# A layer norm folded into the feed-forward product, other functions for the roots, and the causal mask on VectorE

**Trace summary.** How to read it: one execution, slowest core, us unless ns; L and a number is a source line. 1 busy time by engine, 2 the same in 40 slices (tenths; PEclk the granted TensorE clock), 3 DMA queues, 4 the chain that set the end, 5 groups by cost and what they waited for, 6 DMA issues and landing times.

```text
span 1145.2 us, 30133 instructions
## 1 busy us (share of the span) xinstructions
PE 1110.6 (97%) x11994; PEld 828.5 (72%) x11994; DVE 902.3 (79%) x2488; ACT 771.2 (67%) x1100; POOL 635.5 (55%) x347
## 2 busy tenths in 40 slices
PE   7899999999999999999999999999999999999987
PEld 5467677776867777686777768677776877778666
DVE  6677778777787878778787877878788787778896
ACT  5866576666767666776766767676676767667752
POOL 3455664565646456564655646465464656546562
PEclk8999999999999999999999999999999999999999
DMA  5387678787987878889787988979787786968962
GB/s 189 75 147 130 118 130 164 123 160 130 155 138 134 156 131 155 134 151 142 132 161 123 155 138 151 142 128 162 125 152 140 153 138 127 141 132 137 167 124 80
DMA packets 582507, 159.42 MB, mean 139 GB/s; under 512 B 574048, under 2 KB 580320, under 8 KB 582368
## 3 DMA queue, kind: packets, MB, share of 16 engines
q1 hardware_dynamic: 582368, 157.49, 78.1%
HBM read 12.71 MB, written 2.10 MB: 13 GB/s over the span
## 4 chain that ended last, share of the span: by engine, by line
PE 92%; DVE 4%; ACT 2%; issue 1%; DMA 0%; POOL 0%; DVEq 0%; ACTq 0%
PE m_ps L488 14%; PE s_ps L609 10%; PE s_ps L611 10%; PE s_ps L610 10%; PE z_ps L559 7%; PE z_ps L560 7%; PE z_ps L561 7%; PE m_ps L499 7%; PE o_ps L561 3%; PE o_ps L560 3%; PE o_ps L559 3%; PE z_ps L624 1%; PE s_ps L615 1%; PE z_ps L626 1%; PE z_ps L625 1%; PE o_ps L624 1%
## 5 line engine op out<-in xcount | busy, mean ns | idle before, releaser
L454 POOL TENSOR_TENSOR p_lo<-prob,p_hi 128x1280 f16<-128x1280 f32 (+15 forms) x256 | 573.2, 2255 | 459.8 <-ACT p_hi L739 459.8
L750 ACT ACTIVATE prob<-s_ps,exp_bias,c_score 128x1280 f32<-128x1280 f32 (+15 forms) x256 | 322.9, 1261 | 80.2 <-DVE exp_bias L929 80.2
L559 PE MATMUL z_ps<-pt_hi,v_hi 128*128 128x128 f16 x1600 | 281.1, 219 | 1.5 <-DVE acc L938 1.5
L561 PE MATMUL z_ps<-pt_hi,v_lo 128*128 128x128 f16 x1600 | 281.1, 219 | 0.0
L560 PE MATMUL z_ps<-pt_lo,v_hi 128*128 128x128 f16 x1600 | 281.1, 219 | 0.0
L739 ACT CAST p_hi<-prob 128x1280 f16<-128x1280 f32 (+15 forms) x256 | 279.6, 1092 | 1.7
L609 PE MATMUL s_ps<-k_hi,q_hi 128*128 128x512 f16 (+3 forms) x640 | 222.2, 347 | 2.0 <-issue 2.0
L610 PE MATMUL s_ps<-k_lo,q_hi 128*128 128x512 f16 (+3 forms) x640 | 222.1, 347 | 0.0
L611 PE MATMUL s_ps<-k_hi,q_lo 128*128 128x512 f16 (+3 forms) x640 | 219.6, 347 | 0.0
L923 DVE TENSOR_REDUCE neg_max<-s_ps 128x1 f32<-128x640 f32 (+7 forms) x256 | 192.4, 751 | 16.9 <-PE s_ps L615 13.0
L921 DVE TENSOR_REDUCE neg_max_half<-s_ps 128x1 f32<-128x1024 f32 x128 | 156.3, 1221 | 25.3 <-PE s_ps L611 23.4
(11 more groups left out here) (162 smaller groups left out, 2145.4 us busy)
## 6 DMA issues: line engine op xcount, KB each, us to landing
w_raw<-in_weights SPq DMA_DIRECT2D x16, 512.0 KB, 4.3
pt_hi<-p_hi SPq DMA_TRANSPOSE x256, 3.8
pt_lo<-p_lo SPq DMA_TRANSPOSE x256, 3.7
acc<-in_L_attn_x SPq DMA_DIRECT2D x4, 512.0 KB, 6.4
f_raw<-in_L_ffn_factors SPq DMA_DIRECT2D x1, 2048.0 KB, 9.1
out_x<-f_raw SPq DMA_DIRECT2D x16, 128.0 KB, 2.0
bias_row<-in_L_ffn_bias SPq DMA_DIRECT2D x1, 128.0 KB, 9.1
```

The costliest lines, as they stand in the source:

```text
L454: nc.gpsimd.tensor_tensor(out=p_lo[:, p_place(k), columns(k)], in0=prob[:, p_place(k), columns(k)], in1=p_hi[:, p_place(k), columns(k)], o ...
L559: mm(z_bank(k), v_hi[:, hp, b, :], pt_hi[:, pt, b0 + b, :], start=(b == 0), stop=False)
L561: last = mm(z_bank(k), v_lo[:, hp, b, :], pt_hi[:, pt, b0 + b, :], start=False, stop=(b == n - 1))
L750: nc.scalar.activation(prob[:, p_place(k), columns(k)], s_ps[:, :, :].rearrange("p b n -> p (b n)")[:, b0 * BANK:b0 * BANK + w], ACT.Exp, ...
```

**Timings so far.**

| what | us |
|---|---|
| median of three runs | 1147.34 (1146.84 to 1147.49) |
| time of the profiled execution | 1146.95 |
| its span | 1145.2 |
| PE busy | 1110.6 |
| DVE busy | 902.3 |
| ACT busy | 771.2 |
| POOL busy | 635.5 |
| row maximum on DVE: first 1024 columns, 128 tiles | 156.3 (1.221 each) |
| row maximum on DVE: the rest, 256 tiles (eight widths) | 192.4 (0.751 each) |
| ACT idle until DVE's exp_bias, in total | 80.2 |
| PE busy from 1070 to 1100 | 25.08 |
| small steps of the last chain: statistics, aggregate | 0.44, 0.18 |
| root on ACT; each of four Newton steps | 0.21; 0.17 |
| copy of a transposed row; feed-forward product; result | 0.38; 0.86 to 1.13; 0.42 |

**Task.**

```python
def _layernorm(x, axis=-1, eps=1e-05):
    m = jnp.mean(x, axis=axis, keepdims=True)
    v = jnp.var(x, axis=axis, keepdims=True)
    return (x - m) / jnp.sqrt(v + eps)
...
        scores = jnp.einsum('biph,biqh->biqp', k, q)
        mask = jnp.tril(jnp.ones((pos, pos), dtype=x.dtype))
        masked = scores * mask - jnp.float32(10000000000.0) * (1.0 - mask)
        attn = jax.nn.softmax(masked / jnp.sqrt(jnp.float32(d_head)), axis=-1)
        z = jnp.einsum('biqp,biph->biqh', attn, v)
        out = jnp.einsum('df,bqf->bqd', W_O, z_flat)
...
        mixed = jnp.einsum('btd,rde->bte', x, factors)
        mixed = mixed / math.sqrt(rank) + bias
...
    x = x + _L0_attn_ref(_layernorm(x, axis=-1), L0_attn_W_K, L0_attn_W_Q, L0_attn_W_V, L0_attn_W_O)
    x = x + _L0_ffn_ref(_layernorm(x, axis=-1), L0_ffn_factors, L0_ffn_bias)
```

**Change tried.** Three things. The mask product is dropped from the scores; VectorE adds an fp32 mask to the last 128 columns with an operation that also yields their maximum, and takes the maxima left and right of them by themselves. The second layer norm has no normalising pass: once, in the last head, the column means are taken out of the summed factors ("centre"), the rows are transposed as they are, and the result is scaled by each row's reciprocal root. Its groups are pairs of tiles, and single tiles at the end; Newton steps run on GpSimd but for the last tile, and fifteen rows of the feed-forward are placed in the slots instead of eleven. Reciprocal roots come from Ln and Exp, whose function set is loaded once.

```diff
-    LN2_PART = 4
-    LN2_LAG = LAG_OUT + LN2_PART - 1
-    FFN_LAG = LN2_LAG + 2
+    LN2_GROUPS = [(i, i + 2) for i in range(0, QT - 2, 2)] + [(QT - 2, QT - 1), (QT - 1, QT)]
+    FFN_LAG = LAG_OUT + 1
     FFN_IN_SLOTS = QT + LAG_OUT - FFN_LAG
+    FFN_IN_M = QT + 1 - FFN_LAG
...
+    SLOT_PIECES[(H - 1) * QT + 1] = [len(PIECES)]
+    PIECES.append(("centre", H - 1, 0))
...
-                w = cols - (nb - 1) * BANK
-                mm(s_ps[:, b0 + nb - 1, w - P:w], ident_b[:, :], mask_b[:, :],
-                   start=False, stop=True).then_inc(scores_done, 1)
+                last.then_inc(scores_done, 1)
...
+                elif what == "centre":
+                    pe.wait_ge(f_sum_step, R - 1)
+                    for kd in range(KD):
+                        last = mm(to[:, 0:D], spread32[:, :], f_sum[:, kd, :], start=(kd == 0), stop=(kd == KD - 1))
...
             def turn_rows(i):
-                pe.wait_ge(xn2_ready, i + 1)
+                pe.wait_ge(acc_added, TILES - QT + i + 1)
...
-                                               xn2[:, ORDER[i], kd * P:(kd + 1) * P], ident32[:, :])
+                                               acc[:, ORDER[i], kd * P:(kd + 1) * P], ident32[:, :])
...
+            nc.scalar.add_instruction(mybir.InstLoadActFuncSet(name=nc.get_next_instruction_name(), engine=mybir.EngineType.Activation,
+                                                               act_func_set_id=LN_EXP_SET))
...
-            def sqrt_var(call, a, b):
+            def approx_rstd(call, a, b):
                 act.wait_ge(var_ready, call + 1)
-                nc.scalar.activation(std[:, a:b], var_eps[:, a:b], ACT.Sqrt).then_inc(std_ready, 1)
+                nc.scalar.activation(ln_var[:, a:b], var_eps[:, a:b], ACT.Ln).then_inc(ln_done, 1)
+                act.wait_ge(ln_done, call + 1)
+                nc.scalar.activation(rstd0[:, a:b], ln_var[:, a:b], ACT.Exp, scale=-0.5).then_inc(rstd0_ready, 1)
...
-                i = ln2_position(k)
-                if i is not None and i % LN2_PART == 0:
-                    second_std(i // LN2_PART)
-                    nc.scalar.activation(exp_warm[:, :], spread32[:, 0:1], ACT.Exp)
+                second_rstd(k)
...
+            def second_newton(k):
+                n = ln2_group(k)
+                if n is not None and n + 1 < len(LN2_GROUPS):
+                    newton(nc.gpsimd, pool, NC + n, *LN2_GROUPS[n], float(R) ** -0.5)
...
-                v.scalar_tensor_tensor(res[:, ORDER[i], :], ffn_banks(i)[1], float(R) ** -0.5,
-                                       acc[:, ORDER[i], :], ALU.mult, ALU.add).then_inc(res_ready, 1)
+                v.scalar_tensor_tensor(res[:, ORDER[i], :], ffn_banks(i)[1], rstd[:, i:i + 1], res[:, ORDER[i], :],
+                                       ALU.mult, ALU.add).then_inc(res_ready, 1)
...
+            def left_of(k):
+                w = (tile_of(k) + 1) * P
+                return 2 * BANK if w > 2 * BANK else w - P
...
+                if left > 0:
+                    v.tensor_reduce(max_left[:, one], s_flat[:, 0:left], AX.X, ALU.max).then_inc(max_done, 1)
+                    step += 1
+                if w > 2 * BANK:
+                    dve.wait_ge(scores_done, tiles(k))
+                if left > 0:
+                    dve.wait_ge(max_done, step)
+                v.tensor_tensor_reduce(out=s_flat[:, w - P:w], in0=s_flat[:, w - P:w], in1=mask32[:, :], scale=1.0,
+                                       scalar=max_left[:, one] if left > 0 else -3e38, op0=ALU.add, op1=ALU.max,
+                                       accum_out=max_diag[:, one]).then_inc(max_done, 1)
+                step += 1
+                if left < w - P:
+                    v.tensor_reduce(max_right[:, one], s_flat[:, left:w - P], AX.X, ALU.max).then_inc(max_done, 1)
+                    dve.wait_ge(max_done, step + 1)
+                    v.tensor_scalar(max_all[:, one], max_right[:, one], max_diag[:, one], None, ALU.max).then_inc(max_done, 1)
+                    step, top = step + 2, max_all
+                dve.wait_ge(max_done, step)
+                v.tensor_scalar(exp_bias[:, one], top[:, one], c_neg[:, h:h + 1],
                                 float(np.log(P_SCALE)), ALU.mult, ALU.add).then_inc(bias_ready, 1)
```

More of the change, by code:

```diff
@@ L25 @@
 EXPONENT_BITS = 0x7F800000
+LN_EXP_SET = 6
 def preln_attention_ffn(nc, x, weights, factors, bias, out):
@@ L69, in preln_attention_ffn @@
         PIECES += own
-    assert len(set(PIECES)) == len(PIECES) == H * (len(HEAD_PIECES) + 2)
+    SLOT_PIECES[(H - 1) * QT + 1] = [len(PIECES)]
+    PIECES.append(("centre", H - 1, 0))
+    assert len(set(PIECES)) == len(PIECES) == H * (len(HEAD_PIECES) + 2) + 1
     def amax_slot(h):
@@ L152, in ffn_step_of, with ln2_group, group_of @@
         return i if 0 <= i < FFN_IN_SLOTS else None
-    def ln2_position(k):
-        i = k - (TILES - QT) - LN2_LAG
-        return i if 0 <= i < QT - LN2_PART else None
+    def ln2_group(k):
+        i = k - (TILES - QT) - LAG_OUT
+        return [b for a, b in LN2_GROUPS].index(i + 1) if i + 1 in [b for a, b in LN2_GROUPS] else None
+    def group_of(i):
+        return [a <= i < b for a, b in LN2_GROUPS].index(True)
     def run_slots(slot):
@@ L205, in preln_attention_ffn @@
         ident32 = sb("ident32", [P, P], F32)
-        ident_b = sb("ident_b", [P, P], BF16)
-        mask_b = sb("mask_b", [P, P], BF16)
+        mask32 = sb("mask32", [P, P], F32)
         spread32 = sb("spread32", [P, P], F32)
@@ L215, in preln_attention_ffn @@
         c_out = sb("c_out", [P, H], F32)
-        neg_max = sb("neg_max", [P, 2], F32)
-        neg_max_half = sb("neg_max_half", [P, 2], F32)
+        c_neg = sb("c_neg", [P, H], F32)
+        max_left = sb("max_left", [P, 2], F32)
+        max_right = sb("max_right", [P, 2], F32)
+        max_diag = sb("max_diag", [P, 2], F32)
+        max_all = sb("max_all", [P, 2], F32)
         exp_bias = sb("exp_bias", [P, 2], F32)
@@ L224, in preln_attention_ffn @@
         var_eps = sb("var_eps", [P, QT], F32)
-        std = sb("std", [P, QT], F32)
+        ln_var = sb("ln_var", [P, QT], F32)
         rstd0 = sb("rstd0", [P, QT], F32)
         nr = sb("nr", [P, QT], F32)
-        exp_warm = sb("exp_warm", [P, 1], F32)
         nr_var = sb("nr_var", [P, QT], F32)
@@ L278, in ffn_banks @@
         def ffn_banks(i):
-            if i < FFN_IN_SLOTS:
+            if i < FFN_IN_M:
                 return m_ps[:, 0:D], m_ps[:, D:2 * D]
             return s_ps[:, i % 2, 0:D], s_ps[:, 2 + i % 2, 0:D]
-        CONSTS = 5
+        CONSTS = 4
         x_loaded = [sem(f"x_loaded{c}") for c in range(NC)]
@@ L292, in preln_attention_ffn @@
         var_ready = sem("var_ready")
-        std_ready = sem("std_ready")
+        ln_done = sem("ln_done")
         rstd0_ready = sem("rstd0_ready")
@@ L397, in _ @@
         def _(pool):
-            for m in (ident32, ident_b, mask_b):
+            for m in (ident32, mask32):
                 nc.gpsimd.memset(m[:, :], 0.0).then_inc(consts_zero, 1)
@@ L402, in _ @@
             nc.gpsimd.memset(amax[:, :], 0.0).then_inc(consts_ready, 1)
[L403 to L407, removed]
+            pool.wait_ge(consts_zero, 2)
+            nc.gpsimd.affine_select(out=ident32[:, :], in_=ident32[:, :], compare_op=ALU.not_equal, fill=1.0, base=0,
+                                    pattern=[[-1, P]], channel_multiplier=1).then_inc(consts_ready, 1)
+            nc.gpsimd.affine_select(out=mask32[:, :], in_=mask32[:, :], compare_op=ALU.is_ge, fill=-3e38, base=0,
                                     pattern=[[-1, P]], channel_multiplier=1).then_inc(consts_ready, 1)
@@ L437, in _, with residual @@
             first_newton(3)
-            def residual(i):
+            def residual(k):
+                i = k - (TILES - QT) - LAG_OUT
                 if 0 <= i < QT:
-                    pool.wait_ge(xn2_ready, i + 1)
-                    nc.gpsimd.tensor_tensor(out=acc[:, ORDER[i], :], in0=acc[:, ORDER[i], :], in1=bias_row[:, :],
+                    pool.wait_ge(acc_added, tiles(k - LAG_OUT))
+                    if i == 0:
+                        pool.wait_ge(f_sum_step, R - 1)
+                    nc.gpsimd.tensor_tensor(out=res[:, ORDER[i], :], in0=acc[:, ORDER[i], :], in1=bias_row[:, :],
                                             op=ALU.add).then_inc(resid_ready, 1)
+            def second_newton(k):
+                n = ln2_group(k)
+                if n is not None and n + 1 < len(LN2_GROUPS):
+                    newton(nc.gpsimd, pool, NC + n, *LN2_GROUPS[n], float(R) ** -0.5)
             def slot(k):
@@ L447, in slot @@
                     weights_lo(SPLIT_AT[k + LAG_HI])
+                second_newton(k)
                 if exists(k):
@@ L457, in slot @@
                     factor_sum(k - QT + 1)
-                residual(k - (TILES - QT) - LN2_LAG - 1)
+                residual(k)
             run_slots(slot)
-            for i in range(QT + LAG_OUT - LN2_LAG - 1, QT):
```

(112 more changed lines are left out.)

18 lines of the change are left out of this document (2 added, 16 removed).

**After the run.** The kernel now needs 1.9% less time.

The changed kernel takes 1125.6 us (1125.41 to 1125.72, four runs) against 1147.09 us for the kernel before (1146.35 to 1147.49, four runs): ratio 0.9814, 95% interval 0.9802 to 0.9826. That is 21.5 us less; 25 us less had been forecast. One of the four executions of the kernel with the mask put back on TensorE took 1162.32 us at a lower granted clock (0.947); the median of the other three is 1136.20 us, against 1136.28 for the four.

What follows compares the result with a forecast made beforehand. TensorE was taken to bound nearly the whole run, with a chain between four engines setting the pace at the start and end. Gains of 10 + 9 + 4 + 2 = 25 us gave 1122 us, range 1111 to 1134 us.

Steps and rivals of the forecast that it cites:

- The mask product is worth about 13 us where TensorE is full, and 3 us come back; 10 us gained.: On full TensorE: dropping 256 mask products saves about 13 us, about 3 return as short waits, 10 us gained.
- The free fifth of VectorE takes about 45 us.: On VectorE: the added work, an estimated net 0.2 us per tile, some 45 us in all, fits its free time.
- The strongest way to a slower kernel: Between scores and exponential: 0.2 us uncovered in all 256 tiles loses 51 us, giving 1170 us; chance of slower 0.04.
- The end, 13.6 us, shrinks to 4 with 1 to 2 us paid before: 9 us net.: From last attention addition to last result: 13.6 us becomes about 4; earlier feed-forward rows cost 1 to 2; net about 9.
- About 4 us from the two earlier table switches and the passes in the rest of the last head.: In the last head before the end: removing two earlier table switches and normalising passes gains about 4 us.
- About 2 us from the start, where no switch from Sqrt to Exp is left.: At the start of the run: no switch from Sqrt to Exp is left, which gains about 2 us.
- The chances: For the whole kernel's time: faster 0.93, same 0.03, slower 0.04.

**Why the prediction was right, and where it was off.**

The kernel became 21.5 us faster (1147.09 to 1125.6 us, ratio 0.9814, 0.9802 to 0.9826). The cause has two halves of equal size. The first: 256 mask products left TensorE, the engine that fills the run, while VectorE, busy 374 of 470 us in the body, had room for the work that replaced them. With the mask put back on TensorE alone the kernel took 1136.28 us, 10.7 us more than after the change. The second: the end of the kernel, behind the last product that makes values for the next head (the "last values piece", with which the work of fifteen of the sixteen heads ends), lost its table loads, its normalising passes and most of its feed-forward tail. There the span shrank from 100.9 to 89.9 us, and with the mask kept on TensorE to 89.4. The windows of this stretch, before and then after:

```profile
1044.30:1145.20 100.90, 85.63 (x878) 67.41 (x875) 81.59 (x243) 57.66 (x83) 51.83 (x34) 0.98 0.66 124
1033.90:1123.80 89.90, 83.72 (x867) 66.17 (x864) 74.76 (x250) 50.39 (x87) 57.23 (x66) 1.00 0.75 140
```

TensorE stood idle for 15.3 us of it before and for 6.2 after, so 9.1 of the 11.0 us are waits that are gone. Four kernels tell which part of the change took them:

| kernel | last values piece to last addition | to the end |
|---|---|---|
| before | 86.2 | 14.7 |
| with the roots alone from Ln and Exp | 81.0 | 13.6 |
| with roots and fold, mask on TensorE | 81.6 | 7.8 |
| after (the mask on VectorE too) | 82.1 | 7.8 |

The roots took 5.2 us out of the first part and 1.1 out of the second; the fold took 5.8 out of the second and gave 0.6 back in the first, where four more rows of the feed-forward now stand; the mask on VectorE gave back 0.5.

Step by step:

- **"The mask product is worth about 13 us where TensorE is full, and 3 us come back; 10 us gained."** The net was right: 10.4 us ahead of the last values piece, 10.7 us in the totals. Both terms were a little too large. With no mask anywhere the kernel took 1123.73 us, 12.55 us less than with it on TensorE. In the body each product did occupy 0.056 us, but without it TensorE pauses for 0.10 us at one tile of each head, so that a head became 0.80 us shorter and not 0.90. What came back from VectorE was 1.9 us, not 3.
- **"The free fifth of VectorE takes about 45 us."** It was 45.8 us by the busy times of the kernels with and without the mask, and TensorE stayed busy 470.00 of 470 us. That the number was hit is luck in part: the prediction's own rows give 0.29 - 0.14 = 0.15 us per tile, 38 us, which was rounded up, and the operation then took 0.36 us and not 0.29, with a read of 0.14 us behind it. The waits of ScalarE for the exponent's bias rose only from 77.8 to 91.3 us in total between the same two kernels, on an engine that doesn't bound the run. The strongest way to a slower kernel, an uncovered 0.2 us in every tile, did not happen: a head of 16 tiles takes 66.23 us with the mask on VectorE and 66.20 with none. A tile's scores are made six slots ahead of the product that uses its probabilities, which may be why.
- **"The end, 13.6 us, shrinks to 4 with 1 to 2 us paid before: 9 us net."** This step failed, first by its anchor. The chain of waits shows an addition at 1128.18, and that was taken for the last; the last started at 1130.5, off that chain. From there to the last result it was 11.2 us, and 5.2 us after the change, not 4, so 6.0 us, with 0.9 us more from a shorter wait for the last store: 6.9 us to the end. The 1 to 2 us paid before were 0.6 (81.0 to 81.6 in the table). Besides, 13.6 less 4 less 1 to 2 is about 8, not 9. A piece of the chain is what was waited for, not the last of its kind.
- **"About 4 us from the two earlier table switches and the passes in the rest of the last head."** It was 4.1 us between the last values piece and the last addition, but this is the sum of other terms, and the match is luck: 5.2 us from the roots alone, less 0.6 for the fold with its four more rows and 0.5 for the mask. The stretch held six table loads, not two. And a part of the mechanism had been overlooked: in the kernel before, TensorE waited 2.18 us in that head, and its granted clock then had a mean of 0.72 over 6 us, 1.7 us of full clock. With the roots alone from Ln and Exp the kernel took 1141.43 us, 5.6 us less, and had no such fall.
- **"About 2 us from the start, where no switch from Sqrt to Exp is left."** Wrong: the first addition of an attention tile came at 62.7 us instead of 62.2. The load ran from 32.02 to 33.30 while ScalarE had to wait for its bias until 34.75 anyway. Timeline of the kernel before, ScalarE:

```profile
32.02 1.28 ACT L750 ACT_TABLE_LOAD   x1
34.75 1.42 ACT L750 ACTIVATE prob<-s_ps,exp_bias,c_score 128x1280 f32<-128x1280 f32 x1 [1.45 <-DVE exp_bias L929]
```

  With the roots alone changed this load is gone, and the first addition came at 62.5, no earlier than before. The 0.5 us lost are the mask's: the first exponential of the kernel after started at 35.27, as the first tile's maximum now takes more steps on VectorE, and TensorE then waited 2.31 us where it had waited 1.81; with the mask put back on TensorE the first addition came at 62.2. By its own price the load was read rightly: 1.28 us in every row. The Trainium skill (ScalarE: Activation LUTs, What ACT_TABLE_LOAD costs) gives about 1283 ns for the load and about 1380 ns of drain besides, for a switch. The trace agrees with the load and shows no drain: the load at 1096.39 in the kernel with the mask moved alone is followed at 1097.69 by the next operation, 1.30 us on. At the 2.66 us a switch that the Trainium skill gives there, the two loads would by estimate have taken 5.3 us; they took 2.8, and the measurement decides.

The total came out 3.5 us short of the forecast: 2.5 at the start and about 2 at the end were missing, and the mask and the last head gave about 1 more than their terms. The chances were too sure. The gain is 1.9%; whoever calls a change of less than 2% the same time finds the outcome where the prediction had put 0.03, although its range, up to 1134 us, reached far into it.

The parts don't simply add. The mask moved alone gained 6.5 us (1140.53), 4.2 us less than as the last part. That kernel has two more falls of TensorE's clock than the kernel before (three of 1.7 us against one), all in the last head, 3.4 us of full clock; no run takes these falls away by themselves, so that they explain the loss is argued from the size. With the roots changed as well the clock there stayed at 1.00 and the mask cost 1.5 us behind the last values piece instead of 3.5; that kernel took 1133.64 us, 2.9 us over the pure sum (1147.05 - 10.7 - 5.6 = 1130.75). It had a fall of the clock at its start, behind a wait of 2.30 us, that the kernel after doesn't have behind the same wait of 2.31 us. What decides between the two stays open.

**What to carry to other kernels.**

In this kernel work could be moved from a full engine to one that is four fifths busy at more than three times its price (45.8 us added for 12.55 us removed), with a queue between them that is slots deep; the loss came where the pipeline fills and drains. Look for table loads in the stretch where the pipeline drains, and price with them the waits that they cause on TensorE: the three waits of over 2 us there were each followed by a fall that took 1.7 us of full clock. Before a term is taken from a table load, or from a piece of the chain, look up whether another wait ends later, and whether it is the last of its kind.

**What the runs showed of the hardware that was not expected.**

- A maximum over 128 columns with an added mask is two instructions on VectorE: 0.36 us for the operation and 0.14 us for a read of its accumulator, with the next reduction starting 0.28 us behind the first.
- Four falls of TensorE's granted clock near the end, one in the kernel before and three with the mask moved alone, all had a mean of 0.72 over 6 us. Three came behind waits of 2.18, 2.39 and 2.56 us. The fourth came behind two shorter ones, 1.03 and 1.62 us, close together, while in the kernel before the same pair passed without a fall. At the start of the run a wait of 2.31 us passed without a fall in the kernel after, and one of 2.30 us at the same place was followed by one in the kernel with mask and roots changed and no fold. The length of the last wait alone doesn't decide.
- Taking 256 products of 0.056 us from a full TensorE gave 12.55 us and not 14.3: in the body a pause of 0.10 us at one tile of each head stood where the product had been.
